# A two-layer graph network: the message table cut into nine parts instead of four, with its blocks end to end

## Chip, cores and metric

The kernel runs on one core of one Trainium2 chip. The metric is device time in microseconds (us), the median of several executions; lower is better.

## What is computed

Two message-passing layers over a graph of 12,500 nodes and 412,500 edges, each followed by a residual and a layer norm. The edges come sorted by destination.

```python
# layer 0: sum weighted neighbours by dst, then a two-layer perceptron
msg = edge_weight[:, None] * x[src]
out = x + segment_sum(msg, dst)
x = layernorm(x + relu(out @ W1 + b1) @ W2 + b2)
# layer 1: filters from 50 edge attributes, messages summed by SRC
h1 = x @ lin1_w.T
c = 0.5 * (cos(edge_weight * pi / 10) + 1)
W = (softplus((softplus(attr @ nn_w1.T + nn_b1) - LOG2) @ nn_w2.T + nn_b2) - LOG2) * c[:, None]
agg = segment_sum(W * h1[dst], src)
x = layernorm(x + (h1 + agg) @ lin2_w.T + lin2_b)
```

Layer 0 sums by the sorted index; layer 1 sums by the other one, so its messages have to be sorted first. That sort is what the change rearranges.

## The kernel before

The edges are cut into 403 tiles of 1,024 (T, TE), each eight groups of 128 (SUB). The stages follow one another: setup, edges of layer 0, nodes of layer 0, edges of layer 1, nodes of layer 1.

**The sort.** Nodes are cut into 100 buckets of 128 (NB). Layer 1 writes each message, a row of 132 floats, into a table in device memory such that every block of 512 rows (BLOCK) holds messages of one bucket only. Then a block can be summed with four one-hot matmuls and one addition. Where each message goes is planned during layer 0. The tiles are cut into four parts of 101 tiles (PARTS, PT); for each part the kernel counts how many messages each bucket gets (`count_bucket`, L708), turns the counts into numbers of blocks and first rows (`plan_part`, L515 to L537 on DVE, L445 to L451 on PE), and gives each edge its row (its rank, L555 to L590). Each part has a fixed room of 303 blocks (SLOTS); two parts share a table.

**A tile of layer 0.** POOL gathers the rows x[src] with eight indirect DMAs (L434), whose indices ACT has prepared (L413). PE multiplies them with one-hot matrices (L477) and DVE adds the result to `aggT` (L502). Beside this, PE counts bucket members (L465, L467), DVE makes the ranks (L577 `pair`, L581 `ahead`, L583 to L590), and the first layer of the edge network is computed: SP loads 51 rows of attributes (L373), PE multiplies (L483), ACT and DVE form the softplus (L397 to L401, L509), SP stores `hid` (L365). DVE counts one bucket of the next part (L708, between the two L509). SP writes zeros over one block of the table, the last block of a bucket, since a partly filled block must hold nothing else (L376 reads the row, L378 sends the DMA from 128 partitions). The order on every engine is the program's own. SP's order in a tile is: attributes, `hid` out, clear.

**A tile of layer 1.** SP loads `hid`, indices and rows of h1; PE computes filters (L1128); DVE multiplies them into messages (L1285); POOL scatters them into the table with eight indirect DMAs (L1232).

**Turns.** A turn sums three blocks (TURN): SP looks up the turn's row (`find_blocks`, L1070), waits until the scatters of four tiles ago have landed (`written`) and loads 792 KB (L1082); DVE compares (L1314), PE sums (L1158), DVE adds to `aggT` (L1325). The first 105 tiles of layer 1 run alone; the other 298 have a turn each beside them; the turns that are left run as a tail after the last scatter, in pairs, their number worked out by the kernel (`tail`). SUMMING is 298.

```python
for k in range(TABLES):
    with sp.Fori(k * TABLE_TILES, min((k + 1) * TABLE_TILES, T)) as t:   # SP, layer 0
        sp.dma_start(attr[...], attr_cols[...])
        store_hidden(t)
        sp.reg_load(end, ends[0:1, ds(t, 1)])
        sp.dma_start(sorted_d[k][ds(row, BLOCK), :]..., zero[:, :])
```

Of the kernel before, what the change touches and what calls it, by code (L numbers as in the profile page):

```python
# [6 lines left out]
P = 128  # L7
# [7 lines left out]
SUB = 8  # L15
# [15 lines left out]
NB = NPAD // P  # L31
RW = 132
BLOCK = 512
PARTS = 4
PT = -(-T // PARTS)
PART_COLS = PT * SUB
TURN = 3
SLOTS = TURN * PT
PART_ROWS = SLOTS * BLOCK
TABLES = 2  # L40
TABLE_PARTS = PARTS // TABLES
TABLE_TILES = TABLE_PARTS * PT
TABROWS = TABLE_PARTS * PART_ROWS
# [3 lines left out]
SUMMING = T - PT - BEHIND  # L47
PAIRS = NB + SUB
PLAN_STEPS = 9
assert SUMMING % 2 == 0 and TABLE_TILES % 2 == 0  # L50
assert PT * TE // BLOCK + NB < SLOTS and NB < PT


def edge_network_kernel(nc, x_rows, x_cols, src_cols, dst_cols, w_cols, dst_rows,
# [8 lines left out]
    with ctx:  # L63
# [14 lines left out]
        sorted_d = [nc.dram_tensor(f"sorted_messages{k}", [TABROWS + TE, RW], f32, kind="Internal").ap() for k in range(TABLES)]  # L78
# [28 lines left out]
        zero = sb("zero", [P, 4 * RW], f32)  # L107
        zero16 = sb("zero16", [P, P], bf16)
        ends = sb("ends", [P, PARTS * PT], i32)
        tail = sb("tail", [P, 1], i32)  # L110
        slot_node = sb("slot_node", [P, PARTS * SLOTS + TURN], i32)
        slot_row = sb("slot_row", [P, PARTS * SLOTS + TURN], i32)
# [10 lines left out]
        with ExitStack() as c0:  # L123
# [28 lines left out]
            with nc.Block() as block:  # L152
# [95 lines left out]
                def _(dve):  # L248
                    dve.memset(least[:, :], 0).then_inc(cleared, 1)
                    dve.memset(most[:, :], 0).then_inc(cleared, 1)  # L250
                    dve.memset(slot_node[:, PARTS * SLOTS:], NPAD)
                    dve.memset(slot_row[:, PARTS * SLOTS:], 0)
# [53 lines left out]
        with ExitStack() as c1:  # L306
# [3 lines left out]
            with ExitStack() as c2:  # L310
# [16 lines left out]
                at_or_past, used = sb2("at_or_past", [P, SLOTS], bf16), sb2("used_rows", [P, SLOTS], f32)  # L327
                turns_f = sb2("turns_f", [P, 2], f32)
# [15 lines left out]
                parts = [(q, q * PT, min((q + 1) * PT, T)) for q in range(PARTS)]  # L344
# [9 lines left out]
                with nc.Block() as block:  # L354
                    @block.sync
                    def _(sp):
# [13 lines left out]
                        for k in range(TABLES):  # L370
                            with sp.Fori(k * TABLE_TILES, min((k + 1) * TABLE_TILES, T)) as t:
                                wait_apart(sp, z1_set, made(t, 1), passed_sp)
                                sp.dma_start(attr[0:GAUSS + 1, :, :].rearrange("a h e -> a (h e)"), attr_cols[:, ds(t * TE, TE)]).then_inc(attr_in, 16)  # L373
                                store_hidden(t)
                                wait_apart(sp, ends_ready, t + 1, passed_sp)
                                sp.reg_load(end, ends[0:1, ds(t, 1)])  # L376
                                row = sp.snap(end, min_val=0, max_val=TABROWS - BLOCK)
                                sp.dma_start(sorted_d[k][ds(row, BLOCK), :].rearrange("(p g) d -> p (g d)", p=P), zero[:, :]).then_inc(blocks_cleared, 16)  # L378
                        store_hidden(T)
                        for q in range(PARTS):  # L380

                            sp.reg_load(end, ends[0:1, q * PT + NB:q * PT + NB + 1])
                            row = sp.snap(end, min_val=0, max_val=TABROWS - BLOCK)
                            sp.dma_start(sorted_d[q // TABLE_PARTS][ds(row, 2 * BLOCK), :].rearrange("(k p g) d -> p k (g d)", k=2, p=P),
                                         zero[:, :].rearrange("p (o e) -> p o e", o=1).broadcast_to([P, 2, 4 * RW])).then_inc(blocks_cleared, 16)
                        sp.wait_ge(hid_st, 16 * (T + 2))
                        sp.wait_ge(blocks_cleared, 16 * (T + PARTS))
# [99 lines left out]
                    def _(dve):  # L487
# [59 lines left out]
                        for q, first, past_last in parts:  # L547
                            plan_part(q)
                            with dve.Fori(first, past_last) as t:
# [8 lines left out]
                                with dve.Fori(0, windows):  # L558
# [6 lines left out]
                                    for s in range(SUB):  # L565
                                        ins = dve.tensor_scalar(onehot[:, s, :], cols[:, 0:WIN], rel[:, s:s + 1], wgt[:, ds(here + s, 1)],  # L566
                                                                ALU.is_equal, ALU.mult)
# [918 lines left out]
```

## Time and profile before

| what | us |
|---|---|
| median of 3 runs | 11727.35 (11693.91 to 11727.71) |
| the profiled execution, its own time | 11697.92 |
| its span | 11696.3 |
| setup | 0 to 166 |
| edges of layer 0 | 166 to about 5235 |
| nodes of layer 0 | about 5240 to 5390 |
| edges of layer 1, with the tail of turns from about 11150 | 5390 to 11602 |
| nodes of layer 1 | 11602 to 11696 |

Over the span PE is busy 59%, DVE 56%, POOL 54% and ACT 29%. No engine is near full in any long stage, so a tile's time comes from a chain across engines, and one has to look at single tiles. A row of the timeline gives the start, the duration, the engine, the line, the operation with its output and input, and in brackets the idle time of that engine just before and who ended it. "SPq" and "ACTq" are an engine's own sequencer steps, such as the issue of a DMA.

### The profile page before, as it was taken

The numbers are of one execution on the slowest core, as the hardware profiler recorded it, in microseconds if no ns is written. First come the engines' busy times: TensorE is split into PE (matmuls) and PEld (weight loads), VectorE is DVE, ScalarE is ACT, GpSimd is POOL, SyncE is SP. The second block draws the span as 40 slices with busy tenths as digits, with TensorE's granted clock in tenths as the row PEclk, the third lists the DMA queues.
The fourth block names the chain that finished last, engine by engine and source line by source line (L and its number), as shares of the span: only waits on it lengthen the run. The fifth ranks groups of instructions, "written<-read, shape, count | busy, mean of one in ns | idle before, by whom it ended". The sixth has DMA issues, their size and how long they took to land. (4 is left out here: it accounts for less than half of the span.)

```text
span 11696.3 us, 216512 instructions
## 1 busy us (share of the span) xinstructions
PE 6924.0 (59%) x38816; PEld 4972.8 (43%) x38817; DVE 6515.3 (56%) x20428; ACT 3389.7 (29%) x6781; POOL 6340.0 (54%) x6541
## 2 busy tenths in 40 slices
PE   2555565555655566665444456666666666666666
PEld 1333333333333333333323345555555555555566
DVE  7666666666666655555333345555555555555555
ACT  2333333333333333334222222222222222222202
POOL 3666556665666566653555555555555555555500
PEclk8777777777777777778677778877788787888887
DMA  3333333333333334343333344444444444444444
GB/s 101 123 122 124 120 122 123 123 121 120 124 122 123 121 121 124 123 125 121 101 96 101 98 136 152 145 151 147 149 152 151 146 151 154 151 153 149 152 157 150
DMA packets 803242, 1533.31 MB, mean 131 GB/s; under 512 B 193070, under 2 KB 206820, under 8 KB 802707
## 3 DMA queue, kind: packets, MB, share of 16 engines
q1 hardware_dynamic: 593415, 1093.58, 28.8%
q0 software_dynamic: 209456, 436.16, 13.0%
q10 hardware_dynamic: 348, 3.33, 0.1%
q8 instruction: 6, 0.10, 0.0%
q14 instruction: 17, 0.14, 0.0%
HBM read 967.92 MB, written 564.58 MB: 131 GB/s over the span
## 5 line engine op out<-in xcount | busy, mean ns | idle before, releaser
L1232 POOL DMA_INDIRECT sorted_messages<-rows,sidx x3224 | 3255.9, 1010 | 2655.7 <-DVE sidx L1279 1431.2
L434 POOL DMA_INDIRECT xg<-x_rows,gidx x3224 | 3042.3, 944 | 2138.1 <-PE bank L477 1108.8
L483 PE MATMUL bank<-attr,nn 128*128 128x512 f32 x1612 | 1493.1, 1081 | 1739.1 <-DMA attr<-attr_cols 1431.1
L1158 PE MATMUL bank<-hot,block_rows 128*128 128x128 f32 x9312 | 1607.8, 343 | 270.8 <-DVE hot L1314 134.2
L1185 ACT ACTIVATE soft<-bank 128x512 f32<-128x512 f32 x806 | 481.2, 597 | 4115.1 <-remote 2772.5
L1158 PEld LDWEIGHTS bank<-hot,block_rows 128*128 128x128 f32 x9312 | 1520.9, 255 | 325.6 <-issue 305.3
L1128 PE MATMUL bank<-w_nn2T,e_hid 128*128 128x128 f32 x6448 | 1061.5, 311 | 580.9 <-DMA e_hid<-hidden 348.8
L483 PEld LDWEIGHTS bank<-attr,nn 128*128 128x128 f32 x1612 | 468.7, 321 | 2199.9 <-issue 2021.8
L1285 DVE SCALAR_TENSOR_TENSOR rows<-filt,meta,bank 128x128 f32<-128x128 f32 x3224 | 917.2, 343 | 793.2 <-remote 510.5
L1128 PEld LDWEIGHTS bank<-w_nn2T,e_hid 128*128 128x128 f32 x6448 | 983.1, 220 | 787.9 <-DMA e_hid<-hidden 475.4
L397 ACT ACTIVATE soft<-bank 128x512 f32<-128x512 f32 x808 | 474.8, 588 | 2725.1 <-issue 1877.1
L631 PE MATMUL bank<-bias_b,ones 128*128 128x512 bf16 x3627 | 1177.1, 458 | 53.4 <-issue 52.7
L1139 PE MATMUL bank<-h1w,ohT 128*128 128x128 bf16 x3224 | 342.6, 271 | 1383.4 <-DVE ohT L1261 919.1
L477 PE MATMUL bank<-onehot,xg 128*128 128x42 f32 x6448 | 862.1, 288 | 265.3 <-DMA xg<-x_rows,gidx 230.1
L1276 DVE SCALAR_TENSOR_TENSOR filt<-bank,soft 128x512 f32<-128x512 f32 x806 | 555.4, 689 | 766.6 <-issue 425.5
L477 PEld LDWEIGHTS bank<-onehot,xg 128*128 128x128 f32 x6448 | 794.1, 195 | 302.2 <-DMA xg<-x_rows,gidx 261.0
L581 DVE TENSOR_TENSOR bank<-bank,seen 128x100 f32<-128x100 f32 x403 | 109.0, 271 | 1459.0 <-remote 839.2
L1314 DVE TENSOR_TENSOR hot<-cols,block_rows 128x512 f32<-128x512 f32 x1167 | 801.4, 687 | 157.4 <-DMA block_rows<-sorted_messages 111.2
L1139 PEld LDWEIGHTS bank<-h1w,ohT 128*128 128x128 bf16 x3224 | 265.6, 122 | 1453.2 <-issue 1276.7
L631 PEld LDWEIGHTS bank<-bias_b,ones 128*128 128x128 bf16 x3627 | 427.1, 119 | 889.4 <-issue 731.7
L566 DVE TENSOR_SCALAR onehot<-cols,rel,wgt 128x42 f32<-128x42 f32 x3224 | 729.1, 332 | 0.0
L1325 DVE TENSOR_TENSOR aggT<-aggT,bank 128x128 f32 x1164 | 330.0, 284 | 681.5 <-issue 455.3
(182 smaller groups left out, 8166.0 us busy)
## 6 DMA issues: line engine op xcount, KB each, us to landing
block_rows<-sorted_messages SPq DMA_DIRECT2D x389, 792.0 KB
hidden<-hid SPq DMA_DIRECT2D x404, 512.0 KB
e_hid<-hidden SPq DMA_DIRECT2D x403, 512.0 KB
sorted_messages<-zero SPq DMA_DIRECT2D x403, 264.0 KB
dstb<-dst SPq DMA_DIRECT2D x403, 256.0 KB
attr<-attr_cols SPq DMA_DIRECT2D x403, 204.0 KB
xg<-x_rows,gidx POOLq DMA_INDIRECT x3224
sorted_messages<-rows,sidx POOLq DMA_INDIRECT x3224
```

Of the source, the lines that this page charges most:

```text
L434: pool.indirect_dma_start(xg[s][:, :], None, x_rows, bass.IndirectOffsetOnAxis(ap=gidx[s // HALF][:, s % HALF:s % HALF + 1], axis=0),).the ...
L477: nc.tensor.matmul(bank[0][:, 0:WIN], xg[s][:, :], onehot[:, s, :], start=(s == 0), stop=(s == SUB - 1)).then_inc(summed, 1)
L483: nc.tensor.matmul(bank[2 + h][:, :], nn1[:, :], attr[:, h, :], start=True, stop=True).then_inc(z1_set, 1)
L566: ins = dve.tensor_scalar(onehot[:, s, :], cols[:, 0:WIN], rel[:, s:s + 1], wgt[:, ds(here + s, 1)], ALU.is_equal, ALU.mult)
L631: nc.tensor.matmul(unread[:, :], ones3[:, :], bias3["b2"][:, :], start=True, stop=True)
L1128: ins = nc.tensor.matmul(bank[2 + h][:, s * P:s * P + P], hid[:, h, s * P:s * P + P], nn2T[:, :], start=False, stop=(s == HALF - 1))
L1139: ins = nc.tensor.matmul(bank[4 + h][:, s * P:s * P + P], ohT[:, at:at + P], h1w[:, :], start=True, stop=True)
L1158: ins = nc.tensor.matmul(sums[u][:, 0:P], block_rows[k][:, u, s, 0:D], hot[u][:, s, :], start=(s == 0), stop=(s == HALF - 1))
L1232: pool.indirect_dma_start(table, bass.IndirectOffsetOnAxis(ap=sidx[b][h][:, s:s + 1], axis=0), rows[b][h][:, s, :], None).then_inc(landed[ ...
L1276: dve.scalar_tensor_tensor(filt[h][:, :], bank[2 + h][:, :], 0.0, soft2[h][:, :], ALU.max, ALU.add).then_inc(filt_set, 1)
L1285: ins = dve.scalar_tensor_tensor(rows[b][h][:, s, 0:D], filt[h][:, part], meta[:, ds(here + (h * HALF + s), 1), 1], bank[4 + h][:, part], ...
L1314: dve.tensor_tensor(hot[u][:, :, :], cols[:, :].rearrange("p (o n) -> p o n", o=1).broadcast_to([P, HALF, P]), block_rows[k][:, u, :, D:D ...
```

## The change

The sort is cut into nine parts (of 44, 45 or 46 tiles) and 98 buckets. Blocks of consecutive parts lie end to end: four parts in the first table, five in the second. The first free row of a table is carried from part to part by DVE (`part_row`, `last_row`, `part_slot`). Hence:

- Each part needs 98 counts and 98 clears in 44 to 46 tiles, so a tile does two or three of each instead of one. A helper `runs(q)` cuts a part into a loop of tiles with three and a loop with two: 76 tiles with three, 327 with two. A count reads 352 to 368 columns instead of 808. The first count of a tile stands right after `pair`, the second between the two L509, the third behind them.
- A clear is sent from 64 partitions (64 packets of 4,224 bytes) instead of 128 of 2,112. The room behind each table's last block that is cleared at the end of layer 0 is nine blocks per table (two DMAs) instead of two blocks per part (four DMAs).
- Since blocks lie end to end, turn i loads from row 1,536 i of its table, and SP's look-up of the row is gone.
- In layer 1, 51 tiles run alone; then come eight periods of 12 tiles alone and 32 tiles with a turn beside (256 turns). The tail runs what is left in the second table, then what is left in the first.

```diff
-NB = NPAD // P
+NB = -(-N // P)
-PARTS = 4
-PT = -(-T // PARTS)
+PARTS = 9
+PART_TILES = [44, 44, 44, 45, 45, 45, 45, 45, 46]
+SECOND = 4
+AFTER = 3 * TURN
+PERIODS, LONE, BESIDE = 8, 12, 32
+ALONE = T - PERIODS * (LONE + BESIDE)
+CLEAR = 64
...
+                def runs(q):
+                    first, n = PART_FIRST[q], PART_TILES[q]
+                    threes = NB - 2 * n
+                    return ((first, first + threes, 3, 0), (first + threes, first + n, 2, 3 * threes))
...
+                        for q in range(PARTS):
+                            for first, past_last, times, begun in runs(q):
+                                with sp.Fori(first, past_last) as t:
+                                    wait_apart(sp, z1_set, made(t, 1), passed_sp)
+                                    sp.dma_start(attr[0:GAUSS + 1, :, :].rearrange("a h e -> a (h e)"), attr_cols[:, ds(t * TE, TE)]).then_inc(attr_in, 16)
+                                    store_hidden(t)
+                                    wait_apart(sp, ends_ready, q + 1, passed_sp)
+                                    for i in range(times):
+                                        clear(sorted_d[int(q >= SECOND)], t * times + (q * NB + begun - first * times + i))
...
+                        def count_next(q, b):
+
+                            if q < PARTS:
+                                dve.wait_ge(bucket_counts, b + q * NB)
+                                count_bucket(dve, counts, bucket16, cols, hits, q, b).then_inc(bucket_counts, 1)
...
+                            dve.tensor_scalar(part_row[:, then], bank[5][:, 256 + NB - 1:256 + NB], float(BLOCK), part_row[:, here],
                                               ALU.mult, ALU.add).then_inc(plan, 1)
...
+                            dve.tensor_scalar(part_slot[:, then], part_row[:, then], 1.0 / BLOCK, float(SECOND_SLOT if q >= SECOND else 0), ALU.mult, ALU.add).then_inc(plan, 1)
+                            dve.reg_load(filled, part_slot[0:1, here])
...
+                                                      ALU.is_equal).then_inc(pair_set, 1)
+                                    count_next(q + 1, t * times + (begun - first * times))
+                                    dve.wait_ge(counted, t + 2)
...
+                                    hidden(t, 0)
+                                    count_next(q + 1, t * times + (begun - first * times + 1))
+                                    hidden(t, 1)
+                                    if times == 3:
+                                        count_next(q + 1, t * times + (begun - first * times + 2))
...
-            def find_blocks(c, k):
-                sp.reg_load(at, slot_row[0:1, ds(first_slot(c, k), 1)])
-
...
+            in_pairs(sp, 0, ALONE, tile_alone)
             written()
-            load_blocks(0, 0, sorted_d[0], used=False)
...
+            load_blocks(0, 0, 0, 0, used=False)
+            in_periods(sp, 0, SECOND, tile_alone, tile_then_first, tile_then_second)
+            in_periods(sp, SECOND, PERIODS, tile_alone, tile_then_second)
...
+            second, left = tail_pairs(sp, 1), tail_pairs(sp, 0)
+            with sp.Fori(0, second) as c:
                 for k in range(2):
-                    find_blocks(*following(c + pairs, k))
-                    load_blocks(*following(c + pairs, k), sorted_d[TABLES - 1])
+                    load_second(*following(c + pairs, k))
+            load_blocks(second + pairs, 1, 0, FIRST_BESIDE)
+            with sp.Fori(0, left) as i:
+                load_blocks(second + i + (pairs + 1), 0, 0, left_slot(i, 1))
+                load_blocks(second + i + (pairs + 1), 1, 0, left_slot(i, 2))
```

SP in a tile of layer 0, from the attribute load on (L722 is a helper's step, ISA rows are waits and address steps). Before:

```order
L373 DMA attr<-attr_cols 51x1024
L722 REGISTER_ALU
L365 ISA
L365 DMA hidden<-hid 128x2x512
L722 REGISTER_ALU
L376 ISA
L376 TENSOR_LOAD ends
L377 ISA
L378 DMA sorted_messages<-zero 128x528
L371 REGISTER_ALU
L371 COMPARE_AND_BRANCH
```

And with the change, in a tile with two clears:

```order
L404 DMA hidden<-hid 128x2x512
L411 ISA
L411 TENSOR_LOAD ends
L412 ISA
L413 DMA sorted_messages<-zero 64x1056
L411 ISA
L411 TENSOR_LOAD ends
L412 ISA
L413 DMA sorted_messages<-zero 64x1056
L417 REGISTER_ALU
L417 COMPARE_AND_BRANCH
```

Between `hid` out and the branch to the next attribute load stand ten rows where there were seven; a third clear adds four more.

DVE in a tile of layer 0 from `pair` (64 columns) to the ranks. Before, with the wait for PE's counts in the row behind `pair`:

```order
L577 TENSOR_TENSOR pair<-bucket 128x64
L579 REGISTER_ALU
L581 TENSOR_TENSOR bank<-bank,seen 128x100
L582 ISA
L583 TENSOR_TENSOR count<-pair,bank 128x8x8
```

And with the change:

```order
L632 TENSOR_TENSOR pair<-bucket 128x64
L560 ISA
L766 ISA
L766 TENSOR_SCALAR hits,counts<-bucket,cols 128x352
L635 REGISTER_ALU
L637 TENSOR_TENSOR bank<-bank,seen 128x98
```

A count of the next part now stands ahead of that wait.

## Rows read from the trace of the kernel before

**Rows 1.** Windows: busy us (operations) of PE, PEld, DVE, ACT, POOL; clock, DMA.

```profile
3000.00:4000.00 1000.00, 592.56 (x3126) 354.62 (x3124) 636.32 (x1752) 320.05 (x639) 601.64 (x638) 0.73 0.39 122
4000.00:5000.00 1000.00, 621.20 (x3136) 367.50 (x3137) 562.15 (x1615) 323.86 (x645) 608.43 (x646) 0.70 0.40 123
9000.00:10000.00 1000.00, 643.89 (x3875) 529.78 (x3874) 533.32 (x1863) 269.87 (x552) 569.91 (x554) 0.80 0.47 150
11180.00:11600.00 420.00, 298.51 (x2019) 290.65 (x2019) 222.58 (x511) 1.28 (x1) 1.08 (x2) 0.85 0.51 161
```

**Rows 2.** Timeline of all engines, one tile of layer 0 (start, duration, work).

```profile
3416.57 0.33 SPq L373 DMA_DIRECT2D attr<-attr_cols  x1
...
3416.70 0.27 DVE L581 TENSOR_TENSOR bank<-bank,seen 128x100 f32<-128x100 f32 x1 [3.48 <-PE bank L467]
...
3417.52 0.94 POOL L434 DMA_INDIRECT xg<-x_rows,gidx  x1 [2.72 <-PE bank L477]
...
3421.81 0.39 SPq L365 DMA_DIRECT2D hidden<-hid  x1
...
3421.83 3.78 PE L483 MATMUL bank<-attr,nn 128*128 128x512 f32 x4 [3.99 <-DMA attr<-attr_cols]
...
3425.41 0.23 DVE L577 TENSOR_TENSOR pair<-bucket 128x64 f32 x1 [0.70 <-issue]
...
3426.26 0.94 POOL L434 DMA_INDIRECT xg<-x_rows,gidx  x1 [0.30 <-issue]
...
3427.38 0.71 SPq L378 DMA_DIRECT2D sorted_messages<-zero  x1
3428.12 0.21 ACT L413 ACTIVATE gidx<-srci 128x4 int32 x1 [0.46 <-issue]
...
3429.10 0.32 SPq L373 DMA_DIRECT2D attr<-attr_cols  x1
3429.13 0.27 DVE L581 TENSOR_TENSOR bank<-bank,seen 128x100 f32<-128x100 f32 x1 [3.50 <-remote]
...
3429.95 0.94 POOL L434 DMA_INDIRECT xg<-x_rows,gidx  x1 [2.74 <-PE bank L477]
```

**Rows 3.** Clears by source line: ns min/median/max, first and last start.

```profile
L378 SPq MOVE sorted_messages<-zero x403: 15/701/1394, 186.5 to 5207.7; - x135
L378 SPq DMA_DIRECT2D sorted_messages<-zero x403: 3/697/1393, 187.9 to 5207.8; - x135
...
L384 SPq DMA_DIRECT2D sorted_messages<-zero x4: 373/376/387, 5213.1 to 5217.3; - x4
```

**Rows 4.** Timeline of setup: the first of DVE's 100 counts, and the end.

```profile
44.91 1.05 DVE L708 TENSOR_SCALAR_CACHE_REDUCE hits<-bucket,cols 128x808 bf16<-128x808 bf16 x1
...
154.61 0.36 DVE L303 CAST basef<-base 128x403 f32<-128x403 int32 x1
...
155.29 0.19 PE L453 MATMUL bank<-zero,lower 128*128 128x42 bf16 x1 [155.29 <-PEq L152]
```

**Rows 5.** Timeline where the second part begins: DVE's plan and the next gather.

```profile
1432.69 0.16 DVE L515 CAST bucket_rows_i<-bank 100x1 int32<-100x1 f32 x1 [5.58 <-issue]
...
1436.90 0.23 DVE L552 TENSOR_SCALAR rel<-dstf,basef 128x8 f32 x1 [0.27 <-DVE slot_row L537]
...
1441.65 0.94 POOL L434 DMA_INDIRECT xg<-x_rows,gidx  x1 [8.92 <-PE bank L477]
```

**Rows 6.** DMA issues: KB each, us to landing.

```profile
aggT<-x_cols SPq DMA_DIRECT2D x1, 6400.0 KB, 19.3
```

**Rows 7.** Scatters (L1232) in 5500:6700 (tiles alone), then 7000:11000 (turns beside).

```profile
L1232 POOL DMA_INDIRECT sorted_messages<-rows,sidx x696 | 668.1, 960 | 532.0 <-DVE sidx L1279 245.4 <-issue 228.2 <-ACT rows L1194 40.5
...
L1232 POOL DMA_INDIRECT sorted_messages<-rows,sidx x2218 | 2279.4, 1028 | 1723.9 <-DVE sidx L1279 906.9 <-issue 660.7 <-ACT rows L1194 146.1
```

**Rows 8.** Additions of turns (L1325): whole span, then the tail 11180:11600.

```profile
L1325 DVE TENSOR_TENSOR aggT<-aggT,bank 128x128 f32 x1164 | 330.0, 284 | 681.5 <-issue 455.3
...
11180.00:11600.00 420.00, 71.61 (x251) 0.85 0.51 161
```

More of the change, by code:

```diff
@@ L46, with loaded_in, blocks_written, in_order @@
 SPIN0 = 3
-SUMMING = T - PT - BEHIND
 PAIRS = NB + SUB
-PLAN_STEPS = 9
-assert SUMMING % 2 == 0 and TABLE_TILES % 2 == 0
-assert PT * TE // BLOCK + NB < SLOTS and NB < PT
+PLAN_STEPS = 10
+def loaded_in(turn):
+    if turn == 0:
+        return ALONE
+    period, place = divmod(turn - 1, BESIDE)
+    return ALONE + period * (LONE + BESIDE) + LONE + place
+def blocks_written(tile, part, past_last):
+    return sum(max(NB, PART_TILES[q] * TE // BLOCK + 1) for q in range(part, past_last) if PART_FIRST[q + 1] <= tile - BEHIND + 1)
+def in_order(turn):
+    tile = loaded_in(turn) - (turn == 0)
+    if turn < SECOND * BESIDE:
+        return TURN * (turn + 1) <= blocks_written(tile, 0, SECOND)
+    return TURN * (turn + 1) - FIRST_BESIDE <= blocks_written(tile, SECOND, PARTS)
+assert PART_FIRST[PARTS] == T and LONE % 2 == 0 and BESIDE % 2 == 0
+assert all(2 * n < NB < 3 * n for n in PART_TILES)
+assert all(in_order(i) for i in range(PERIODS * BESIDE))
+assert FIRST_BESIDE < SECOND * NB and SECOND_BESIDE < (PARTS - SECOND) * NB
 def edge_network_kernel(nc, x_rows, x_cols, src_cols, dst_cols, w_cols, dst_rows,
@@ L369, in _ @@
                         end = sp.alloc_register("sp0_end")
[L370 to L378, printed above, removed]
@@ L379, in _, with clear @@
-                        store_hidden(T)
[L380 to L385, printed above, removed]
+                        def clear(table, e):
+                            sp.reg_load(end, ends[0:1, ds(e, 1)])
+                            row = sp.snap(end, min_val=0, max_val=TABROWS - BLOCK)
+                            sp.dma_start(table[ds(row, BLOCK), :].rearrange("(p g) d -> p (g d)", p=CLEAR), zero[0:CLEAR, :]).then_inc(blocks_cleared, 16)
@@ L532, in plan_part @@
[L532 to L537 removed]
+                            dve.wait_ge(seen_set, PART_FIRST[q] + 1)
@@ L1211, in _ @@
                 act.sem_inc(s, CREDIT)
-            in_pairs(act, 0, alone, windows_of)
-            with act.Fori(0, pairs) as c:
-                for k in range(2):
-                    windows_of(c * 2 + (alone + k), (alone + k) % 2)
+            in_pairs(act, 0, T, windows_of)
         @block.gpsimd
```

299 lines of the change are left out of this document (171 added, 128 removed).

## The prediction

> **What bounds the kernel now.** I read the stages first, then single tiles in the timeline, then the lines that the change touches. In the two windows of layer 0 [rows 1] no engine is busy two thirds of the time, so neither is full. POOL makes 638 gathers in 1,000 us, eight to a tile: 12.5 us a tile. In the second window, whose tiles count no buckets any more, DVE has 74 us less to do and POOL makes 646. So the DVE counts cost next to nothing there: about 1%, of which part belongs to the boundaries of parts.
>
> The timeline of one tile [rows 2] shows what does set the pace. POOL's first gather starts at 3417.52, its eighth at 3426.26, the next first one at 3429.95: 8.74 us of gathers, then about 3.7 us until the next can start, 2.7 of it idle. The period is 12.43 us. Beside that runs a second chain, of SP: attributes are issued at 3416.57, PE multiplies them from 3421.83, ACT makes the next indices at 3428.12, POOL uses them at 3429.95. The attributes of the next tile are issued at 3429.10, 12.53 us after the last ones. Both chains close in about the same time, and that is the point on which this change turns: how much later may the attributes be? The index is ready at 3428.33 and used at 3429.95, 1.6 us later; some of that is the release itself, so I put the spare at 0.6 to 1.2 us.
>
> SP is slow there. From `hid` out (3421.81) to the next attributes (3429.10) it takes 7.29 us for about ten steps, 0.73 us each, although it waits for nothing but its own steps. By source line a clear's register step and its DMA take 0.70 us each beside tiles, the same DMA 0.376 us at the end of the layer, where POOL gathers nothing, and there the four clears start 4.2 us apart in all, 1.4 us each [rows 3]. After the last gather SP is faster: from the clear at 3427.38 to the attributes at 3429.10 are 1.72 us.
>
> In layer 1 a tile alone takes 1200 × 8 / 696 = 13.79 us, one with a turn beside it 4000 × 8 / 2218 = 14.43 us [rows 7]: a turn beside costs 0.64 us. In the tail, where POOL has nothing left [rows 1], 251 additions in 420 us are 83.7 turns, 5.02 us each [rows 8].
>
> **The change part by part.** Terms are against the profiled execution, 11,697.9 us, which is 29 us below the median of the three runs and near their fastest.
>
> *Setup.* DVE's 100 counts run from 44.91 to 154.61, 1.10 us apart, and the next block of every engine starts at 155.29 behind them [rows 4]. A count over 352 columns: `pair` (64 columns) takes 0.23 us [rows 2], a count of 808 takes 1.05 [rows 4], so about 1.1 ns a column, and 1.10 − 456 × 1.1 ns = 0.60 us. 98 × 0.60 = 59 instead of 110: **−50** (bounds: no gain by column, −2; all in proportion to columns, −62).
>
> *Counts beside tiles.* Two or three of 0.6 us instead of one of 1.1. The first stands ahead of L581, where DVE sits idle 3.50 us [rows 2], between `pair` at 3425.41 and 3429.13; it fits. The second takes the old place and is half as long, so `hid` goes out 0.45 us earlier. The third follows the second half of `hid` and pushes only the start of the next tile, which has that idle time as cover: **0**. If the cover is gone, 327 × 0.1 us and 76 × 0.7 us.
>
> *Clears.* A two-clear tile has three SP steps more before the next attributes (four for a clear, one wait step fewer), a three-clear tile seven. At SP's quiet pace (1.4 us per clear) that is +1.0 and +2.4 us, at its slow one +2.2 and +5.1. `hid` is 0.45 us earlier, which leaves +0.6 to +1.7 and +2.0 to +4.7. The steps that are added come at the end, behind POOL's last gather, where the fast pace was seen, so I take the lower ends: two clears are inside the spare, **0** for 327 tiles; three clears overdraw it by some 1.1 us, **+84** for 76 tiles. Bounds: 0 (all within the spare or behind another wait) to 327 × 1.1 + 76 × 4.1 = +670. What waits behind SP: the attributes, hence PE's L483, the softplus on ACT, the indices behind it on ACT, and so POOL.
>
> As DMAs, the clears have 1.2 times 264 KB more per tile. The DMA share is 0.39 [rows 1], so there is room. The halved number of partitions speaks for itself only through a rule: the Trainium skill (SBUF — State Buffer, Door 1: The DMA port swizzle) says that partitions 0 to 63 reach half of the 16 ports, so that a transfer from them gets half the bandwidth. By the full rate it states a 270 KB clear would be an estimated 0.6 us from 128 partitions and 1.2 us from 64. No row before shows a transfer from 64 partitions; by the rule the two clears would still occupy the queue for some 2.5 us ahead of the attributes, and the sum would come out as in the slower rival below.
>
> *Plans.* Nine instead of four, one of them in setup as before. Where the second part begins, POOL sits idle 8.92 us instead of 2.7 [rows 5]: 6.2 us each, five more: +31. DVE's plan takes 4.2 us (1432.69 to 1436.90); it has a few steps more, with a register load, some 0.8 us × 9 = +7. Together **+38** (bounds +25 to +60). Each part's loop is now two; from the plan into the next loop DVE idles 0.27 us [rows 5], I take 1 us for each of nine switches: **+9** (0 to +20).
>
> *End of layer 0.* 18 blocks of 264 KB are cleared instead of 8, 2.6 MB more. The 6,400 KB that arrive in 19.3 us [rows 6] are 0.34 MB/us: +8; two DMA issues fewer, −3: **+5** (0 to +17, the latter at the 161 GB/s of the tail).
>
> *Layer 1.* 42 tiles lose their turn: 42 × 0.64 = **−27**. SP's two look-up steps go from 256 tiles and the tail: 0, since the same tiles wait for POOL's scatters (bound −164, if the whole price of a turn is SP's).
>
> *Tail.* Before, 1,164 additions [rows 8] are 388 turns, 298 beside tiles and 90 in the tail. With the reference's edges I count 436 blocks in the first table and 549 in the second. 384 of each are summed beside tiles; 165 are left in the second (28 pairs of turns) and 52 in the first (one turn and 9 pairs): 75 turns. 15 fewer × 5.02 = **−75** (bounds −60 to −85: the last pair may be cut differently).
>
> Sum: −50 + 0 + 84 + 38 + 9 + 5 − 27 − 75 = −16: **11,682 us**. Against the median a change of under 0.3% (35 us) can't be told from none, so the forecast is no difference that can be measured, on the fast side. Three terms (setup, tail, turns beside: −152) are read directly; the clears decide.
>
> **The rivals.**
>
> *The clears are hidden altogether.* POOL's chain would set the pace as before; the third clear comes when SP is quick. For it: the quick steps behind 3427.38. Against it: attributes already go out only 0.03 us ahead of L581 at 3429.13. Without the 84: −100, 11,598 us.
>
> *SP becomes layer 0's bound (slower).* The second clear is made at the slow pace or its packets lie ahead of the attributes, so that every tile's attributes overdraw the spare. It decides from about 0.25 us a tile: 403 × 0.25 = 100 eats what the other terms save. With 0.4 us in two-clear tiles and 1.6 in the others: 131 + 122 − 100 = +153, 11,851 us; at the bound above +570, 12,268 us. For it: 0.70 us a step over most of the tile. Against it: the added steps lie where POOL has just stopped.
>
> *The turns beside become cheaper.* If the look-up was what a turn costs, 256 × 0.64 = 164 come off the forecast: 11,518 us. For it: SP's steps are slow beside gathers, and may be beside scatters. Against it: in layer 1 POOL waits for DVE's indices and messages, not SP.
>
> **How the numbers follow.** Forecast 0.37, hidden clears 0.22, SP as bound 0.35, cheaper turns 0.06. The forecast's own range is 11,640 to 11,720, a third of which is faster by over 35 us and hardly any slower. Faster: 0.22 + 0.06 + 0.12 = 0.40. Slower: 0.33, as a little of the SP case stays within the bound. Same: 0.27. The range reaches from below the hidden clears with a better setup and tail, 11,585, to somewhat above the middle of the SP case, 11,880; outside lie the cheaper turns and the SP case's upper third.
>
> **What would show it.** Setup should end near 105 us. In layer 0, tiles with two clears should repeat every 12.4 us and those with three about 1.1 us later, with ACT's index step as what POOL waits for; if two-clear tiles take 12.7 or more, the SP rival holds, and if all take 12.4, the first. Boundaries should show some 19 us eight times. In layer 1 tiles should stay at 13.8 and 14.4, and the page should have 331 × 3 = 993 additions of turns, 75 turns in a tail of about 375 us. A second layer-0 rate above 12.7, or a turn beside worth nothing, would make the forecast wrong.

## The result and the profile after

The changed kernel takes 11,921.69 us (median of 9 runs, 11,884.96 to 11,924.93) beside 11,697.49 us for the kernel before: a ratio of 1.0189, 95% interval 1.0170 to 1.0208. It is slower by 1.9%, beyond the upper end of the range. The two profiled executions differ by 200 us (spans 11,896.2 and 11,696.3), and the stages show where. The table's stretches are differences of starts in the two timelines (L637 is L581 of before, the scatters L1331 are L1232), and each begins where the one above ends; the last column is the forecast's terms:

| stretch | before | after | difference | forecast |
|---|---|---|---|---|
| start to the first L637 | 176.0 | 126.7 | −49 | −50 |
| first to last L637 (layer 0's tiles, 402 intervals) | 5026.1 | 5254.1 | +228 | +131 |
| last L637 to the last scatter of layer 1's first tile | 207.0 | 225.2 | +18 | +5 |
| from there to the last scatter of the last tile | 5731.5 | 5804.6 | +73 | −27 |
| last scatter to the end (tail, nodes) | 555.8 | 485.6 | −70 | −75 |

**Setup and tail came as forecast.** The first counts and the block's end in the timeline after, to be read against [rows 4]:

```profile
43.89 0.58 DVE L766 TENSOR_SCALAR_CACHE_REDUCE hits<-bucket,cols 128x352 bf16<-128x352 bf16 x1
...
44.51 0.58 DVE L766 TENSOR_SCALAR_CACHE_REDUCE hits<-bucket,cols 128x352 bf16<-128x352 bf16 x1
...
104.83 0.08 DVE L766 DVE_READ_ACCUMULATOR hits<-bucket,cols 128x1 f32 x1
...
105.50 0.19 PE L499 MATMUL bank<-zero,lower 128*128 128x42 bf16 x1 [105.50 <-PEq L183]
```

A count takes 0.62 us from start to start (forecast 0.60), and every engine goes on at 105 us instead of 155. The additions of turns on the page and in the window of the tail, against [rows 8]:

```profile
L1424 DVE TENSOR_TENSOR aggT<-aggT,bank 128x128 f32 x993 | 281.1, 283 | 594.5 <-issue 359.4
...
11430.00:11800.00 370.00, 62.15 (x218) 0.83 0.51 159
```

993 additions are the 331 turns that the forecast counted; 218 additions in 370 us are 5.09 us a turn.

**Layer 0.** The windows that answer to [rows 1] (busy us and operations of PE, PEld, DVE, ACT, POOL; clock, DMA share, GB/s):

```profile
3000.00:4000.00 1000.00, 571.96 (x2981) 342.67 (x2979) 616.82 (x1872) 304.90 (x608) 575.61 (x609) 0.70 0.51 141
...
4000.00:5000.00 1000.00, 576.94 (x2988) 346.09 (x2989) 600.11 (x1811) 307.04 (x612) 578.22 (x612) 0.70 0.51 141
```

POOL makes 609 and 612 gathers in 1,000 us instead of 638 and 646: 13.1 us a tile instead of 12.5, while the DMA share rose from 0.39 to 0.51. Sorted by kind and averaged from one L637 to the next, two-clear tiles take 12.91 us in the first eight parts (279 of them) and 12.58 in the last one, which counts nothing; three-clear tiles take 13.25. Before it was 12.46. Now two tiles with two clears in the timeline, to be read beside [rows 2]:

```profile
1084.08 0.31 SPq L419 DMA_DIRECT2D attr<-attr_cols  x1
...
1084.76 0.94 POOL L480 DMA_INDIRECT xg<-x_rows,gidx  x1 [2.77 <-PE bank L523]
...
1088.92 0.07 SPq L404 DMA_DIRECT2D hidden<-hid  x1
...
1089.43 3.39 PE L529 MATMUL bank<-attr,nn 128*128 128x512 f32 x4 [4.53 <-DMA attr<-attr_cols]
...
1093.27 3.36 SPq L413 DMA_DIRECT2D sorted_messages<-zero  x2
...
1096.46 0.27 DVE L637 TENSOR_TENSOR bank<-bank,seen 128x98 f32<-128x98 f32 x1 [3.47 <-remote]
...
1097.22 0.31 SPq L419 DMA_DIRECT2D attr<-attr_cols  x1
1097.28 0.95 POOL L480 DMA_INDIRECT xg<-x_rows,gidx  x1 [2.82 <-PE bank L523]
...
1101.39 0.13 SPq L404 DMA_DIRECT2D hidden<-hid  x1
...
1103.60 3.78 PE L529 MATMUL bank<-attr,nn 128*128 128x512 f32 x4 [7.10 <-DMA attr<-attr_cols]
1104.43 4.29 SPq L413 DMA_DIRECT2D sorted_messages<-zero  x2
...
1106.03 0.95 POOL L480 DMA_INDIRECT xg<-x_rows,gidx  x1 [0.30 <-issue]
...
1109.27 0.31 SPq L419 DMA_DIRECT2D attr<-attr_cols  x1
...
1109.79 0.27 DVE L637 TENSOR_TENSOR bank<-bank,seen 128x98 f32<-128x98 f32 x1 [3.98 <-PE bank L513]
...
1110.56 0.46 ACT L459 ACTIVATE gidx<-srci 128x4 int32 x2 [1.13 <-issue]
...
1111.65 0.95 POOL L480 DMA_INDIRECT xg<-x_rows,gidx  x1 [4.68 <-PE bank L523]
```

At 1097.22 the attributes go out 0.76 us behind L637, where before they went out 0.13 us ahead of L581. Then PE takes them up 6.38 us later (1103.60), not 5.26. ACT has the next indices at 1110.56, and POOL, whose first gather of the tile had started at 1097.28, starts the next at 1111.65, after 4.68 us of idle time instead of 2.7: a tile of 14.37 us. The tile ahead of it, from 1084.76 to 1097.28, took 12.52, since its attributes (1084.08) were early enough. Quick and slow tiles mix: of the two-clear tiles 135 take under 12.55 us and 115 over 12.9.

Why they are late stands in SP's own rows. `hid` goes out at 1088.92, the two clears (one row, x2, from the first issue to the end of the second) take from 1093.27 to 1096.63, the attributes follow at 1097.22. In the next tile it is 1101.39 for `hid` and 1104.43 to 1108.72 for the clears. POOL's last gather of that tile runs from 1106.03 to 1106.98, so the second clear is done 1.74 us behind its end, and only what follows is quick, some 0.6 us. This holds throughout: in four of five tiles the last of SP's steps that takes over 0.5 us ends 0.9 to 1.7 us behind the end of the last gather, after the change as before it. From `hid` out to the next attributes SP takes 8.3 us in the median two-clear tile of the first eight parts and 9.2 us in a three-clear one, where it took 7.2 before.

**Boundaries.** POOL's first gather of the second part, against [rows 5]:

```profile
704.97 0.95 POOL L480 DMA_INDIRECT xg<-x_rows,gidx  x1 [8.36 <-PE bank L523]
```

8.36 us of idle time instead of 8.92: the longer plan costs nothing at this place. From L637 to L637 the eight boundaries take 19.4 us on average; before, three took 19.2.

**Layer 1.** The scatters of a stretch of tiles alone and of one with a turn beside, against [rows 7]:

```profile
L1331 POOL DMA_INDIRECT sorted_messages<-rows,sidx x431 | 415.6, 964 | 335.4 <-issue 128.7 <-DVE sidx L1378 115.8 <-ACT rows L1296 84.3
...
L1331 POOL DMA_INDIRECT sorted_messages<-rows,sidx x240 | 238.0, 992 | 208.3 <-DVE sidx L1378 121.6 <-issue 68.2 <-ACT rows L1296 18.5
```

The second window gives 445 × 8 / 240 = 14.83 us a tile with a turn beside, where [rows 7] gave 14.43. Over all such tiles, from one eighth scatter to the next, it is 14.83 against 14.46; tiles alone take 13.86 against 13.75.

### The profile page after: what moved, and what is told of

The parts are those of the page before. It is cut to its first block and busy times, and to the rows that moved or that the text cites. A ratio compares the mean times of both kernels' runs of the same rounds, so it can differ in the third digit from the quotient of the medians.

```text
span 11896.2 us, 214999 instructions
## 1 busy us (share of the span) xinstructions
PE 6742.1 (57%) x37493; PEld 4850.0 (41%) x37494; DVE 6379.4 (54%) x21106; ACT 3390.0 (28%) x6781; POOL 6252.1 (53%) x6541
## 3 DMA queue, kind: packets, MB, share of 16 engines
q1 hardware_dynamic: 583239, 1179.58, 33.6%
## 5 line engine op out<-in xcount | busy, mean ns | idle before, releaser
L1331 POOL DMA_INDIRECT sorted_messages<-rows,sidx x3224 | 3158.3, 980 | 2824.0 <-DVE sidx L1378 1599.5
L1251 PE MATMUL bank<-hot,block_rows 128*128 128x128 f32 x7944 | 1422.7, 355 | 245.5 <-issue 128.7
L1251 PEld LDWEIGHTS bank<-hot,block_rows 128*128 128x128 f32 x7944 | 1361.4, 268 | 282.4 <-issue 276.2
L1232 PE MATMUL bank<-h1w,ohT 128*128 128x128 bf16 x3224 | 352.5, 276 | 1635.3 <-DVE ohT L1360 1113.9
L1232 PEld LDWEIGHTS bank<-h1w,ohT 128*128 128x128 bf16 x3224 | 274.4, 124 | 1700.3 <-issue 1606.7
L637 DVE TENSOR_TENSOR bank<-bank,seen 128x98 f32<-128x98 f32 x403 | 108.0, 268 | 1215.5 <-PE bank L513 662.1
L1413 DVE TENSOR_TENSOR hot<-cols,block_rows 128x512 f32<-128x512 f32 x996 | 684.6, 687 | 128.1 <-DMA block_rows<-sorted_messages 99.2
L1424 DVE TENSOR_TENSOR aggT<-aggT,bank 128x128 f32 x993 | 281.1, 283 | 594.5 <-issue 359.4
```

Of the source, the lines that this page charges most:

```text
L1232: ins = nc.tensor.matmul(bank[4 + h][:, s * P:s * P + P], ohT[:, at:at + P], h1w[:, :], start=True, stop=True)
L1251: ins = nc.tensor.matmul(sums[u][:, 0:P], block_rows[k][:, u, s, 0:D], hot[u][:, s, :], start=(s == 0), stop=(s == HALF - 1))
L1331: pool.indirect_dma_start(table, bass.IndirectOffsetOnAxis(ap=sidx[b][h][:, s:s + 1], axis=0), rows[b][h][:, s, :], None).then_inc(landed[ ...
L1413: dve.tensor_tensor(hot[u][:, :, :], cols[:, :].rearrange("p (o n) -> p o n", o=1).broadcast_to([P, HALF, P]), block_rows[k][:, u, :, D:D ...
```

## The experiments

All kernels are compared with the kernel before on their own chip, and the chips differ: it took 11,763 us on that of the first four, 11,689 on that of the next. So edits are read against a kernel with the same code on the same chip where there is one. "Layer 0" below is the time from the first to the last L637 of the profiled execution, "beside" the mean of tiles with a turn beside.

### Layer 0: steps, bytes, or both

Four single edits. Counts of a tile all behind `pair`:

```diff
-                                    count_next(q + 1, t * times + (begun - first * times))
+                                    for i in range(times):
+                                        count_next(q + 1, t * times + (begun - first * times + i))
...
-                                    count_next(q + 1, t * times + (begun - first * times + 1))
                                     hidden(t, 1)
-                                    if times == 3:
-                                        count_next(q + 1, t * times + (begun - first * times + 2))
```

> All counts of a tile stand behind `pair`, in DVE's idle time ahead of the wait for PE's counts, none between or behind the two halves of `hid`. Theory 1 (SP's steps make the attributes late): `hid` goes out 0.7 us earlier, at 4.2 us behind the addition that starts a tile's ranks instead of 4.9, the first clear falls ahead of SP's slow stretch, and two-clear tiles of the first eight parts go from 12.91 to about 12.58 us, what they take in the last part, which counts nothing: some 279 x 0.33 + 70 x 0.3 = 110 us less than the changed kernel, about 11,810 us. Theory 2 (the bytes of the clears delay attributes and gathers): two-clear tiles stay at 12.9, within 0.3% of the changed kernel.

Clears from 128 partitions:

```diff
-CLEAR = 64
+CLEAR = 128
```

> Clears go out from 128 partitions with 128 packets of 2,112 bytes, as before the change; everything else is the changed kernel. Theory 1 (SP's steps): no step is added or taken away, so no difference, within 0.3% of the changed kernel (11,922 us). Theory 2 (transfers from 64 partitions take twice as long, and the attributes lie behind them in the queue): the attributes land 0.6 us or more earlier in every tile that was late, two-clear tiles go from 12.9 to about 12.5 us, 100 to 200 us less.

The look-up put back (layer 1; its layer 0 is that of the changed kernel and serves as the control of this chip):

```diff
                 tile_alone(t, b)
+                sp.reg_load(at, slot_node[0:1, ds(first_slot(*following(c, k)), 1)])
                 written()
                 load_first(*following(c, k))
...
```

> The changed kernel with the two look-up steps of SP put back into the tiles with a turn beside (a load of a register that nothing uses, ahead of the wait for the scatters), so that the load of the turn's blocks goes out later again. Theory A (without the look-up the load goes out earlier and lies beside the transfers of `hid`): tiles with a turn beside go from 14.83 back to about 14.45 us, 256 x 0.38 = 97 us less. Theory B (the periods, or the place of the blocks, make these tiles slower): they stay at 14.8 us or get slower, the time within 0.3% or above.

Attributes of the next tile behind the first clear:

```diff
...
+                        load_attr(0)
...
+                                        store_hidden(t)
+                                        wait_apart(sp, ends_ready, q + 1, passed_sp)
+                                        for i in range(times):
+                                            clear(sorted_d[int(q >= SECOND)], t * times + (q * NB + begun - first * times + i))
+                                            if i == 0 and lo < T - 1:
+                                                load_attr(t + 1)
```

> SP issues the attributes of the next tile behind the first clear of a tile instead of behind the last one; the clears themselves stay. Theory 1 (the attributes are late because SP makes the clears first): attributes go out about 2 us earlier, two-clear tiles and three-clear tiles both take 12.4 to 12.5 us, 170 to 200 us less than the changed kernel, about 11,740 us. Theory 2 (the bytes of the clears): less than 60 us gained, as the same bytes move in each tile.

| kernel | ratio to before | layer 0 | two-clear, parts 1 to 8 | three-clear | beside |
|---|---|---|---|---|---|
| look-up back (control of layer 0) | 1.0255 [1.0232, 1.0277] | 5291 | 12.99 | 13.39 | 15.18 |
| counts behind `pair` | 1.0179 [1.0162, 1.0195] | 5209 | 12.74 | 13.03 | 15.18 |
| 128 partitions | 1.0154 [1.0137, 1.0171] | 5179 | 12.71 | 13.03 | 15.14 |
| attributes behind the first clear | 1.0144 [1.0127, 1.0161] | 5176 | 12.73 | 12.80 | 15.16 |

Neither theory had it alone. Each edit takes 82 to 115 us off layer 0, whether it brings SP's issue of the attributes forward (counts, order of the attributes) or only changes how the same bytes travel. The first two gain less than theory 1 expected (82 us for 110, and 115 for 170 to 200). With 128 partitions SP issues the attributes no earlier than in the control (0.27 us behind L637 in both, medians), but PE takes them up 5.47 us after the issue instead of 5.77. So the bytes count; the page's row of SP's queue, after and with 128 partitions:

```profile
q1 hardware_dynamic: 583239, 1179.58, 33.6%
```

```profile
q1 hardware_dynamic: 640839, 1179.58, 30.3%
```

The same 1,179.58 MB take 33.6% of the engines' time from 64 partitions and 30.3% from 128. Between 1,000 and 5,000 us a clear's packet of 4,224 bytes takes 279 ns on average, one of 2,112 bytes 88 ns in the other kernel: 1.6 times as long per byte. The edit doubles the size of a packet along with halving the partitions, so the two are not told apart. The Trainium skill (SBUF — State Buffer, Door 1: The DMA port swizzle) says that partitions 0 to 63 reach half of the ports; the trace agrees in direction, with 1.6 instead of 2. The forecast gave this rule no share of the sum.

To part steps from bytes, two kernels. In one, the second and third clear move 64 bytes; in the other, one transfer clears two or three adjacent blocks. Both clear all blocks once more behind the loop, so their whole time says nothing here.

```diff
...
+                            else:
+                                sp.dma_start(table[ds(row, 1), 0:16], zero[0:1, 0:16]).then_inc(blocks_cleared, 16)
...
```

> The changed kernel, but the second and third clear of a tile move only 64 bytes; SP's steps stay. All blocks are cleared once more behind the loop over tiles in big transfers, which makes the whole longer by about 1,000 us or more, so only the tiles of layer 0 are read. If SP's steps cost the time: two-clear tiles stay at 12.9 us, three-clear tiles at 13.2. If the bytes do: both go to 12.45 us. If half and half: 12.65 and 12.8.

```diff
-                                    for i in range(times):
-                                        clear(sorted_d[int(q >= SECOND)], t * times + (q * NB + begun - first * times + i))
+                                    clear(sorted_d[int(q >= SECOND)], t * times + (q * NB + begun - first * times), times)
...
```

> The changed kernel, but a tile clears its two or three blocks with one transfer over adjacent blocks: the bytes stay, SP's steps are those of one clear. All blocks are cleared once more behind the loop, so only the tiles of layer 0 are read. If SP's steps cost the time: 12.45 us for two-clear and three-clear tiles. If the bytes do: 12.9 and 13.2. If half and half: 12.65 and 12.8.

The window 1000:5000 of the changed kernel (repeated on another chip), of steps alone, of bytes alone, in this order:

```profile
1000.00:5000.00 4000.00, 2301.42 (x12013) 1379.06 (x12012) 2460.63 (x7459) 1227.90 (x2450) 2312.24 (x2451) 0.71 0.51 141
```

```profile
1000.00:5000.00 4000.00, 2349.42 (x12274) 1411.27 (x12275) 2504.34 (x7604) 1256.15 (x2506) 2366.46 (x2508) 0.71 0.41 120
```

```profile
1000.00:5000.00 4000.00, 2393.95 (x12235) 1435.07 (x12235) 2493.43 (x7577) 1251.89 (x2497) 2359.53 (x2498) 0.71 0.53 144
```

POOL makes 2,451, 2,508 and 2,498 gathers; the DMA share is 0.51, 0.41 and 0.53. By kind of tile: with the steps alone two-clear tiles take 12.59 us, with the bytes alone 12.64, with both 12.86 to 12.91 (before: 12.46). So each costs 0.13 to 0.18 us, and together they cost 0.40 to 0.45, more than their sum. Three-clear tiles take 12.80 and 12.90 us, and 13.25 with both. Two-clear tiles of the first eight parts in us, all medians but the last column; "tile" is a tile's time, and the changed layer 0 is that of the run with one loop, below, on the same chip:

| kernel | from `hid` out to the attributes' issue | attributes' issue against L637 | from there to PE | tile | tile, mean |
|---|---|---|---|---|---|
| before (another chip, all tiles) | 7.19 | 0.13 ahead | 5.37 | 12.41 | 12.46 |
| changed layer 0 | 8.35 | 0.27 behind | 5.52 | 12.58 | 12.87 |
| steps alone | 8.08 | 0.52 behind | 5.25 | 12.50 | 12.59 |
| bytes alone | 7.56 | 0.13 ahead | 5.23 | 12.62 | 12.64 |

With the steps alone the attributes go out 0.65 us later in the tile, and the spare takes up most of it. With the bytes alone they are not late at all, and yet nearly every tile is longer: POOL's idle time before the first gather is 2.93 us (quartiles 2.90 and 2.98) instead of 2.72. So the bytes cost time beside the gathers, by a step of that chain that no run singles out. With both, the attributes go out late and also take longer to reach PE, and late tiles pull the mean above the median: POOL's idle time is over 3.0 us in 40% of all tiles, before in 3%.

All three layer-0 edits in one kernel, with the changed kernel and the kernel before repeated beside it:

> The three layer-0 edits together: all counts behind `pair`, clears from 128 partitions, attributes issued behind the first clear. If they act on one and the same lateness (the attributes), the sum is no better than the best of them, some 115 us in layer 0 against the control. If steps and bytes cost apart from each other, layer 0 gains up to 200 us: two-clear and three-clear tiles both near 12.45 us, and the time is within 0.5% of the kernel before, the rest being layer 1.

> The changed kernel unchanged, as a control beside the others on one chip. Both theories: 1.9% above the kernel before, as in the first comparison; its layer 0 and its tiles with a turn beside give the values against which the single edits are read.

> The kernel before, for a trace on the chip of this comparison: its tiles alone and with a turn beside. If the chip makes tiles with a turn beside slower, they take over 14.7 us here; if the change does, they take 14.45 us as in the first trace.

The three edits take 11,679.74 us, a ratio of 0.9995 [0.9985, 1.0006]; the changed kernel on the same chip 1.0172 [1.0140, 1.0203]. Layer 0 goes from 5,236 to 5,049 us, two-clear tiles to 12.45, three-clear tiles to 12.22. The window 1000:5000 and one tile of the timeline (lines have moved: L417 is the attribute load, L644 the L637 of after, L465 the index step):

```profile
1000.00:5000.00 4000.00, 2497.77 (x12491) 1493.00 (x12488) 2597.85 (x7683) 1276.58 (x2546) 2405.98 (x2546) 0.71 0.45 147
```

```profile
1090.79 0.94 POOL L486 DMA_INDIRECT xg<-x_rows,gidx  x1 [2.70 <-PE bank L529]
...
1094.25 0.21 SPq L404 DMA_DIRECT2D hidden<-hid  x1
...
1098.51 0.71 SPq L413 DMA_DIRECT2D sorted_messages<-zero  x1
...
1102.11 0.02 SPq L417 DMA_DIRECT2D attr<-attr_cols  x1
1102.18 0.20 ACT L465 ACTIVATE gidx<-srci 128x4 int32 x1 [2.37 <-DMA xg<-x_rows,gidx]
1102.41 0.27 DVE L644 TENSOR_TENSOR bank<-bank,seen 128x98 f32<-128x98 f32 x1 [1.79 <-remote]
...
1102.82 0.34 SPq L413 DMA_DIRECT2D sorted_messages<-zero  x1
...
1103.22 0.94 POOL L486 DMA_INDIRECT xg<-x_rows,gidx  x1 [2.71 <-PE bank L529]
```

The attributes (1102.11) go out ahead of L644, the second clear behind them (1102.82) between POOL's last and first gather, and first gathers start 12.43 us apart (1090.79, 1103.22), with the 2.7 us of idle time of [rows 2]. This accounts for layer 0: against the 5,017 us of the kernel before on this chip, 31 us are left: eight boundaries of 20.1 us for three of 19.1 cost 41, and somewhat shorter tiles give back 10.

### Layer 1: the turn beside a tile

The look-up, above, changed nothing: 15.18 us beside a tile with it, 15.14 to 15.18 without. (These means shift by up to 0.06 us with the row at which a tile is taken to begin.) Theory A fell. Next, no periods:

```diff
-PERIODS, LONE, BESIDE = 8, 12, 32
+PERIODS, LONE, BESIDE = 8, 0, 32
...
```

> The changed kernel with the lone tiles of the eight periods moved ahead: 147 tiles alone, then 256 with a turn beside without a break; the same turns, the same tail. Theory B (the periods make tiles with a turn beside slower): those tiles go from about 14.8 to the 14.45 us of the kernel before, 256 x 0.38 = 97 us less than the control. Theory C (it is the table whose blocks lie end to end, or the chip): they stay at the control's value, within 30 us of the control.

1.0137 [1.0116, 1.0158], 14.70 us beside a tile, where the changed kernel on this chip took 14.77 and the kernel before 14.35. So chip and periods leave most of it. In these tiles DVE carries out about the same number of register, branch and load steps as before (51), but they take 6.14 us a tile instead of 5.75. A difference in the code is that tile numbers are worked out from two loop counters. One loop instead of two:

```diff
...
+        def tiles(first, past_last, turns):
+            with engine.Fori(first, past_last) as c:
                 for k in range(2):
...
-        with engine.Fori(first, past_last if last_turn is None else past_last - 1) as p:
-            lone(p)
-            with engine.Fori(0, BESIDE // 2) as i:
-                for k in range(2):
-                    beside(p, i, k, tile_and_turn)
+                    turns[k](c * 2 + (ALONE + k), (ALONE + k) % 2, c, k)
...
```

> As the run without periods (147 tiles alone, then 256 with a turn beside), but the tiles with a turn beside stand in one loop, as in the kernel before, instead of a loop within a loop, so that each engine's tile number is worked out from one loop counter instead of two. Theory D (longer address steps on DVE make these tiles slower): DVE's steps shrink by some 0.4 us a tile and the tiles go from 14.7 to about 14.4 us, 256 x 0.35 = 90 us less than the changed kernel. Theory C (the table whose blocks lie end to end, or where the tensors lie): they stay at 14.7 us, and the time within 30 us of the run without periods.

> The three layer-0 edits and the one loop of layer 1 together. Theory D: layer 0 at its 12.45 us a tile and tiles with a turn beside at 14.4 us, about 90 us less than the three edits alone, 0.7% to 0.9% below the kernel before. Theory C: the three edits alone, no different from the kernel before.

The first gave 1.0110 [1.0093, 1.0127] and 14.50 us beside a tile, the second 0.9960 [0.9947, 0.9974], but 14.72 us in its profiled execution, which was its slowest. DVE's steps took 5.85 us in the first and 5.91 in the second. Both gained less than theory D expected (about 90 us in the first, 0.7% to 0.9% below the kernel before in the second). One more comparison on one chip: the nested loop put into the kernel before, the periods written out, and the pair with and without nesting again:

```diff
...
-            with dve.Fori(0, pairs) as c:
+            def two_tiles(c):
                 for k in range(2):
                     windows_of(c * 2 + (alone + k), (alone + k) % 2)
                     add_turn(c, k)
+            nested(dve, 0, pairs, two_tiles)
```

> The kernel before with one edit: its loop over tiles with a turn beside is a loop within a loop on SP, PE and DVE (two rounds of half as many), so that tile numbers there are worked out from two loop counters, as in the changed kernel. Nothing else moves. Theory D (longer address steps): the 298 tiles with a turn beside take 0.15 to 0.4 us more each, the time is 45 to 115 us above the kernel before. Theory C (the table or the scatter of executions): no difference, within 0.3%.

```diff
-        with engine.Fori(first, past_last if last_turn is None else past_last - 1) as p:
+        for p in range(first, past_last):
             lone(p)
...
```

> The three layer-0 edits with the eight periods written out one after the other, so that they stay but every loop has one counter. Theory D: 30 to 90 us less than the three edits with the nested loop, as in the kernel with one loop and no periods. If it is the periods and not the loops: no gain over the three edits with the nested loop.

> The three layer-0 edits with nested loops once more, as the control of the two beside it: 0.0% to 0.1% from the kernel before under both theories.

> The three layer-0 edits with one loop and no periods once more. Theory D: 30 to 50 us less than the control with nested loops, 0.3% to 0.45% below the kernel before. Theory C: no different from the control.

| kernel | ratio to before | DVE's steps a tile | beside |
|---|---|---|---|
| before, nested | 0.9976 [0.9964, 0.9988] | 5.78 | 14.30 |
| three edits, nested | 0.9988 [0.9977, 0.9999] | 6.23 | 14.77 |
| three edits, periods written out | 0.9947 [0.9930, 0.9964] | 5.86 | 14.56 |
| three edits, one loop | 0.9954 [0.9937, 0.9971] | 5.82 | 14.64 |

In the changed kernel the nested loop costs: without it 0.3% to 0.4% less, some 40 to 48 us, with or without periods. Put into the kernel before it cost nothing (it was even 0.24% faster). But there DVE's steps hardly got longer (5.78 us against 5.71 and 5.75 in the two traces of before), so the edit did not bring about what it was to test; it only shows that nesting was harmless there. In the changed kernel it is taken from SP, PE and DVE at once, so its price is shown, but not that DVE's longer steps are what costs. What is left, 14.56 us against the 14.35 and 14.46 of before, was tried with two more edits on the version with the periods written out:

> The three layer-0 edits with the periods written out (every loop with one counter), and SP's two look-up steps put back into the tiles with a turn beside. If the load of a turn's blocks going out earlier is what is left of the slower tiles: from 14.56 to about 14.4 us, 30 to 50 us less than the kernel with the periods written out, 0.8% below the kernel before. If not: the same 0.5% below the kernel before, or a little less.

> The three layer-0 edits with the periods written out, and tables of 570 blocks instead of 951, enough for this input, so that the tables and what is allocated behind them lie elsewhere in device memory. If the place in memory is what is left of the slower tiles: tiles with a turn beside move from 14.56 us by 0.1 or more to either side, the time by 25 us or more. If not: the same 0.5% below the kernel before.

They gave 0.9989 [0.9976, 1.0002] and 0.9985 [0.9974, 0.9996], 14.89 and 14.88 us beside a tile, on a chip that ran the kernel before in 11,783.57 us and on which the version without these edits was not run. DVE's steps took 5.96 and 6.21 us there, though every loop had one counter, so they follow more than the counters. Neither brought a gain; what either does by itself stays open.

## Why the forecast was wrong

- **The step that failed first** is "The steps that are added come at the end, behind POOL's last gather, where the fast pace was seen, so I take the lower ends: two clears are inside the spare, **0** for 327 tiles". Two-clear tiles cost 0.45 us in the first eight parts (279 × 0.45 = 126 us) and 0.16 in the last. SP's steps are the smaller part of that. SP's slow pace lasts some 1.5 us past the last gather's end (median), so the place named was wrong ([rows 2] had it: the clear's issue at 3427.38 starts behind the last gather, 3426.26 + 0.94 = 3427.20, and takes 0.71 us); but the lower end taken, +1.0, came out at +1.1 (8.3 instead of 7.2 us from `hid` to the attributes). And with the steps alone a two-clear tile costs 0.13 us, so the spare held nearly all of them. What it did not hold is steps and bytes together. The rival "SP becomes layer 0's bound" named packets ahead of the attributes and 0.4 us a tile, and came nearest: 11,851 us. That is partly luck: its clears cost 253 us where those tiles cost some 190, and it has nothing of layer 1's loss.
- **The bytes** were costed at nothing ("there is room" in a DMA share of 0.39), and this is the larger part of a two-clear tile's miss: 0.18 us alone and 0.28 on top of the steps, where the steps cost 0.13 alone and 0.23 on top of the bytes. A mean share doesn't tell what lies ahead of one transfer in its queue, or beside a gather.
- **Three-clear tiles** came near in size, 13.25 us, 0.8 more than before against the 1.1 forecast, but by luck: the forecast had it from SP's steps alone, and these cost 0.34 (12.80); the bytes made up the rest.
- **Counts** were costed at nothing. Their time on DVE is hidden, but the one between the halves of `hid` holds `hid` back, and so SP's first clear: with all counts behind `pair`, `hid` goes out 4.1 us behind L637 instead of 4.9 (two-clear tiles), and layer 0 lost 82 us of its 5,291. The forecast had `hid` 0.45 us earlier than before; it was 0.2.
- **Layer 1** was forecast at −27 and came at +73. That each turn beside costs the same 0.64 us as before was the assumption that failed: it was 0.97 (14.83 − 13.86). The loop within a loop accounts for 40 to 48 of the 100 us, by a way that stays open; the periods by themselves for 26 in one comparison, within its scatter, and for nothing in the other; the rest is not settled.
- Setup (−49 for −50) and the tail (−70 for −75) came as worked out. The boundaries took 19.4 us each, for 19; five more of them cost some 36 us where plans and loop switches had been put at 47. The stretch with the clears at the end of layer 0 took 18 us more instead of 5, past the bounds given (0 to 17); in the kernels with clears from 128 partitions it took 9 to 13 more, so the 64 partitions, or the larger packets, are a part of it.

The version with the three edits and the periods written out beats both kernels: 11,644.08 us, 0.9947 [0.9930, 0.9964] of the kernel before. The gains in setup and tail were real; the change lost them in layer 0 through lateness that three small edits remove.

## What to carry to other kernels

Before work is put on an engine that only issues, follow it to the transfer behind it and ask how late that may be; an engine with "idle" time may be running slow steps one after the other. Late steps and added bytes can cost more together than apart: test them both ways. And how a loop is written can cost too, here 40 to 48 us.

## What was not expected of the hardware

SP's steps have two paces. Beside gathers a clear's DMA issue takes 0.70 us in the median, and 0.376 us where POOL is quiet [rows 3]; two clears took 3.36 and 4.29 us in the tiles shown, where those of [rows 3] at the end of the layer start 1.4 us apart. The slow pace ends only 0.9 to 1.7 us behind the last gather's end, in four of five tiles. Packets of 4,224 bytes from 64 partitions took 1.6 times as long per byte as packets of 2,112 bytes from 128. And tiles with a turn beside took 14.77, 14.83 and 15.14 to 15.18 us on three chips with the same layer 1, while tiles alone stayed at 13.8 to 13.9.
